# Experts' 176 inner rows split as 128 + 48 in place of 88 + 88, in a mixture-of-experts block on one core

## The chip, the cores and the metric

The kernel runs on one core of one Trainium2 chip. The metric is the device time of one execution in microseconds. The kernel before takes 553.01 us (median of 3 runs, 552.28 to 553.51).

## What is computed

For x of shape (8, 128, 256): a gated cross-attention with 16 heads adds to x; then a mixture of experts on the 8 x 128 = 1024 tokens of 256 numbers adds to it again. The second half, which the change concerns, is:

```python
scores = sigmoid(xf @ w_router)                       # 32 experts
combine = scores of the 6 chosen experts of each token, else 0
g = einsum('th,ehm->etm', xf, gate_w)                 # M = 176 inner rows per expert
u = einsum('th,ehm->etm', xf, up_w)
eo = einsum('etm,emh->eth', silu(g) * u, down_w)
routed = einsum('te,eth->th', combine, eo)
shared = (silu(xf @ sh_gate_w) * (xf @ sh_up_w)) @ sh_down_w   # 2 x 176 inner rows
out = x + tanh(g_ffn) * (routed + shared)
```

All is fp32. The kernel splits each fp32 factor of these products into a high and a low fp16 half and sums three fp16 products: high x high, high x low, low x high.

## The kernel before

All five engines run hand-written programs, with semaphores between them; there is no planner. Five stages follow one another.

**Attention** (0 to about 320 us) runs in nine periods, one batch each, in the order that the list TURNS gives. Beside it the weights of the 32 experts are prepared, four in a period. SyncE loads expert r + 4 (`load_expert`, L403 to L406: gate, up, down, 176 KB each) into `raw`. ACT (`scale_weights`, L661 on) writes 64 times the weight, rounded to fp16, into `pk`: gate and up at L666, down at L668. VectorE (`low_weights`, L1307 on) writes what is left, the low half, at L1311 and L1314. SyncE then, in this order, loads the next raw expert into the place that is free and stores `pk` to the table PACK in memory (L432 gate and up, L433 down). ACT may scale expert r only when the stores through r - 2 have landed. Before its first period SyncE issues four experts' loads, a fill of `rows_by_expert` with zeros (L413) and waits for that fill.

**Shared expert.** 16 units (8 batches, 2 halves of the 352 inner rows), `shared(i)` on each engine: gate/up products of unit i (`gate_up`, six fp16 products of 352 columns, L980), the turn of unit i - 1 (`turn`, L991), the down products of unit i - 2 (`down`, six products of 256 columns, L1004). Among the first units stand the last token transposes, router logits (L916), ranks and the counts of tokens per expert (L1039), for which VectorE waits to make the table of blocks (L1044 turns three of its columns). Between these, ACT evaluates silu and copies turned rows (high half), VectorE multiplies and subtracts (low half).

**Expert blocks.** Tokens are sorted by expert into at most 79 blocks of 128 rows. `step(b, ...)` on each engine does, on TensorE: the turn of the tokens of block b + 1 (L1058, four fp16 transposes), gate/up of block b (L1076, six products of 352 columns), the turn of block b - 1's h = silu(g) * u (L1088: two fp32 transposes of 88 columns of h), the down products of block b - 2 (L1096: six products of 256 columns; the contraction has 88 rows, for both halves c of the 176). ACT: the copy of turned tokens (L775), silu (L791), the high half of the turned h (L798). VectorE: h (L1458), the low half (L1466), the result (L1471). GpSimd scatters it to memory (L607). Steps 15 on run in a loop, eight blocks a turn. SyncE fetches the packed weights of an expert into a ring of eight places (`fetch_expert`, L441 and L444) once the last block that used the place is done.

**Sums.** The six rows of each token are read back (L470); for three batches TensorE adds them by 18 plain fp32 products with the identity (L1112, 256 columns), VectorE does the rest. Then the output is stored.

The attention sums L893 and L897 are plain fp32 products on four tiles of 32 stationary columns each, side by side (`tile_position=(0, 32 * g)`); L862 and L876 use tiles of 32 contraction rows.

Of the kernel before, what the change touches and what calls it, by code (L numbers as in the profile page):

```python
# [6 lines left out]
F16 = mybir.dt.float16  # L7
# [10 lines left out]
MH = M // 2  # L18
# [29 lines left out]
WD = 2 * 2 * T  # L48
# [34 lines left out]
def build(nc, x, ctx_in, g_xattn, g_ffn, Wq, bq, Wk, bk, Wv, bv, Wo, bo, w_router, corr_bias,  # L83
          gate_w, up_w, down_w, sh_gate_w, sh_up_w, sh_down_w, out):
    with ExitStack() as stack:
# [110 lines left out]
        D = pk[0:MH, :, WW:WX].rearrange("p b (c a n) -> p b c a n", c=2, a=2)  # L196
        sg = sb("sg", [128, 2, M])
        h = sb("h", [128, 2, M])
        hT = sb("hT", [MH, 2, 2, 2, 128], F16)
# [11 lines left out]
        bh = sb("bh", [128, 2, M])  # L211
        bhT = sb("bhT", [MH, 2, 2, 2, 128], F16)
# [179 lines left out]
        def _(sp):  # L392
# [25 lines left out]
            def period(kind, n):  # L418
# [3 lines left out]
                for i in range(4):  # L422
# [10 lines left out]
                    sp.dma_start(PACK[r, 0:MH, WW:], pk[0:MH, i % 2, WW:]).then_inc(stored, 16)  # L433
# [3 lines left out]
            def fetch_expert(e, u):  # L437
# [6 lines left out]
                sp.dma_start(ring_w[0:MH, WX * u + WW:WX * (u + 1)], PACK[e, 0:MH, WW:]).then_inc(downs_in, 16)  # L444
# [169 lines left out]
        def _(act):  # L614
# [46 lines left out]
            def scale_weights(r, i, kind):  # L661

                act.wait_ge(w_in[i], (r - i) * (48 // RAW) + 48)
# [4 lines left out]
                act.activation(D[:, i % 2, :, 0, :], draw[:, i, :, :], ACT.Copy, scale=WS).then_inc(d_hi, 1)  # L668
# [59 lines left out]
            def high(i, buf, fresh=False):  # L728
# [4 lines left out]
                act.activation(hT[:, buf, 0, :, :], ps[0:MH, HT_BANK[buf], 0:256].rearrange("p (c t) -> p c t", c=2),  # L733
# [48 lines left out]
            def step(b, j, u, given):  # L782
# [11 lines left out]
                if since(b, 1) and until(b - 1):  # L794
# [3 lines left out]
                    act.activation(bhT[:, 1 - buf, 0, :, :], ps[0:MH, 3 - buf, 0:256].rearrange("p (c t) -> p c t", c=2),  # L798
# [9 lines left out]
        def _(pe):  # L808
# [175 lines left out]

            def turn(i):
# [4 lines left out]
                for c in range(2):  # L990
                    last = pe.transpose(ps[0:MH, bank, 128 * c:128 * c + 128], h[:, buf, MH * c:MH * c + MH],  # L991
                                        ident[:, :])
                last.then_inc(hT_filled, 1)

            def down(i):
# [5 lines left out]
                n = 0  # L1001
                for c in range(2):
                    for a, w in ((0, 0), (0, 1), (1, 0)):
                        last = pe.matmul(ps[:, bank, 0:T], hT[:, par, a, c, :], D[:, par, c, w, :],  # L1004
                                         start=(par == 0 and n == 0), stop=(par == 1 and n == 5))
                        n += 1
                last.then_inc(y_done, 1)
# [57 lines left out]
            def step(b, j, u, given):  # L1065
# [19 lines left out]
                if since(b, 1) and until(b - 1):  # L1085
                    pe.wait_ge(bh_done, b)
                    for c in range(2):
                        last = pe.transpose(ps[0:MH, 3 - buf, 128 * c:128 * c + 128],  # L1088
                                            bh[:, 1 - buf, MH * c:MH * c + MH], ident[:, :])
                    last.then_inc(bhT_filled, 1)  # L1090
                if since(b, 2) and until(b - 2):
                    pe.wait_ge(bhT_done, b - 1)
                    n = 0
                    for c in range(2):
                        for a, w in ((0, 0), (0, 1), (1, 0)):
# [3 lines left out]
                            n += 1  # L1099
# [415 lines left out]
```

## Time and profile before

| | us |
|---|---|
| median of 3 runs | 553.01 |
| lowest, highest | 552.28, 553.51 |
| the profiled execution | 558.05 |
| its span, first to last instruction | 556.2 |
| busy: TensorE, VectorE, ACT, GpSimd | 404.9, 373.3, 257.6, 203.7 |

Times inside the profile are those of one execution, counted from its first instruction. PE is TensorE's matmuls, PEld its weight loads, DVE VectorE, ACT ScalarE, POOL GpSimd, SP SyncE; "q" behind a name is the engine's sequencer, which issues DMAs. Matmuls are pipelined: the duration of one is longer than its distance to the next.

### The profile page before, as it was taken

What the parts mean: (1) busy time and instruction counts of PE and PEld (TensorE: products, weight loads), DVE (VectorE), ACT (ScalarE), POOL (GpSimd) and SP (SyncE); (2) the same over time, 40 slices, a digit from 0 to 9 for tenths busy, and PEclk for the clock granted to TensorE, in tenths of its full rate; (3) what the DMA queues carried; (4) which work ended last, traced back from release to release, by engine and by line L of the source; (5) the groups of instructions that cost most, each with busy time, mean ns of one, the idle gap of its engine ahead of it and who ended that gap; (6) DMA issues with size and microseconds to landing.
All of it is one profiled execution on the core that took longest, in us unless ns stands there. A gap on an engine that the chain in (4) does not pass through costs nothing.

```text
span 556.2 us, 13021 instructions
## 1 busy us (share of the span) xinstructions
PE 404.9 (73%) x3567; PEld 262.9 (47%) x3568; DVE 373.3 (67%) x1010; ACT 257.6 (46%) x481; POOL 203.7 (37%) x351
## 2 busy tenths in 40 slices
PE   0553386675857838578384865989999999999994
PEld 0322243243433424334142343758777777777773
DVE  8273557769688788886978577636555555555567
ACT  1313353754436535365245432336665555556630
POOL 3230011311433504435222526205555555555560
PEclk9855677786686868777668688989999999999999
DMA  8965536242472442835435643955687888884486
GB/s 233 347 135 186 186 95 219 80 157 80 126 238 96 160 149 90 262 105 161 147 124 175 176 139 121 331 166 170 197 253 251 255 263 261 253 263 154 128 347 258
DMA packets 76733, 104.74 MB, mean 188 GB/s; under 512 B 12630, under 2 KB 57782, under 8 KB 76694
## 3 DMA queue, kind: packets, MB, share of 16 engines
q1 hardware_dynamic: 58038, 71.88, 41.9%
q10 hardware_dynamic: 12560, 14.16, 8.7%
q0 software_dynamic: 6096, 18.23, 8.7%
q8 instruction: 19, 0.31, 0.2%
q14 instruction: 20, 0.16, 0.1%
HBM read 57.33 MB, written 46.91 MB: 187 GB/s over the span
## 4 chain that ended last, share of the span: by engine, by line
PE 32%; DMA 24%; DVE 21%; issue 9%; SPq 7%; ACT 4%; POOL 1%; DVEq 1%; ACTq 0%; POOLq 0%
DMA wide<-split_weights 14%; PE ps L893 7%; DVE nmx L1205 6%; PE ps L897 6%; PE ps L1076 5%; DMA rows_by_expert<-filling 4%; PE ps L1096 3%; DMA wide<-picked_rows 3%; ACT wide L648 3%; DVE rD L1221 3%; SPq L454 2%; DMA split_weights<-pk 2%; PE ps L876 2%; PE ps L962 2%; PE ps L1058 1%
## 5 line engine op out<-in xcount | busy, mean ns | idle before, releaser
L1205 DVE TENSOR_REDUCE nmx<-ps 128x4 f32<-128x1024 f32 x64 | 76.7, 1220 | 27.9 <-PE ps L862 26.6
L1076 PE MATMUL ps<-wide,bxT 128*128 x474 | 85.1, 317 | 0.5 <-ACT bxT L775 0.5
L607 POOL DMA_INDIRECT picked_rows<-by,bid x79 | 78.1, 989 | 15.1 <-POOL tick L606 13.8
L1458 DVE SCALAR_TENSOR_TENSOR bh<-ps,bx,bsg 128x176 f32<-128x176 f32 x79 | 31.7, 401 | 68.6 <-ACT bsg L791 62.7
L648 ACT ACTIVATE wide<-ps 128x1024 f32<-128x1024 f32 x64 | 63.8, 1024 | 25.3 <-PE ps L876 25.0
L775 ACT ACTIVATE bxT<-ps 128x512 f16<-128x512 f16 x79 | 47.2, 597 | 41.3 <-PE ps L1058 26.2
L1096 PE MATMUL ps<-wide,bhT 88*128 x474 | 65.0, 273 | 0.2
L893 PE MATMUL ps<-wide,vM 128*32 128x256 f32 x512 | 52.7, 490 | 3.7 <-ACT wide L648 3.7
L563 POOL DMA_INDIRECT rows_by_expert<-pay,place x48 | 49.6, 1033 | 12.6 <-issue 11.7
L1076 PEld LDWEIGHTS ps<-wide,bxT 128*128 128x128 f16 x474 | 43.7, 99 | 17.5 <-issue 0.7
L897 PE MATMUL ps<-wide,onesM 128*32 128x256 f32 x512 | 51.1, 476 | 0.0
L510 POOL TENSOR_TENSOR qkl<-qk,qkh 128x512 f16<-128x512 f32 x8 | 9.2, 1153 | 108.5 <-DVE qkh L1189 108.5
L1096 PEld LDWEIGHTS ps<-wide,bhT 88*128 88x128 f16 x474 | 45.3, 98 | 6.5 <-issue 1.2
L876 PE MATMUL ps<-q2S,kB 32*128 32x256 f16 x256 | 27.5, 324 | 23.4 <-DVE nmx L1205 11.9
L606 POOL TENSOR_TENSOR tick<-zeros 128x1 f32<-128x1 f32 x79 | 14.5, 184 | 81.2 <-DVE by L1471 81.0
L862 PE MATMUL ps<-kS,qS 32*128 32x256 f16 x256 | 23.8, 309 | 23.1 <-ACT kS L638 13.4
L798 ACT ACTIVATE bhT<-ps 88x256 f16<-88x256 f32 x79 | 29.9, 379 | 20.8 <-issue 14.1
L1311 DVE SCALAR_TENSOR_TENSOR pk<-raw,pk 128x704 f16<-128x704 f32 x34 | 30.4, 895 | 11.5 <-ACT pk L666 10.1
L1466 DVE TENSOR_TENSOR bhT<-ps,bhT 88x256 f16<-88x256 f32 x79 | 33.2, 420 | 6.6 <-ACT bhT L798 2.5
L666 ACT ACTIVATE pk<-raw 128x704 f16<-128x704 f32 x34 | 27.1, 798 | 21.6 <-DMA split_weights<-pk 21.4
L627 ACT ACTIVATE qk<-ps,bias 128x256 f32<-128x256 f32 x16 | 6.7, 470 | 62.7 <-PE ps L825 62.7
L904 PE MATMUL ps<-ob,wT 128*128 128x256 f32 x16 | 8.7, 639 | 34.1 <-DVE nmx L1205 30.1
(218 smaller groups left out, 768.5 us busy)
## 6 DMA issues: line engine op xcount, KB each, us to landing
bx<-rows_by_expert ACTq DMA_DIRECT2D x72, 160.0 KB
split_weights<-pk SPq DMA_DIRECT2D x32, 352.0 KB
wide<-split_weights SPq DMA_DIRECT2D x32, 352.0 KB
raw<-in_L_ffn_gate_w SPq DMA_DIRECT2D x32, 176.0 KB
raw<-in_L_ffn_up_w SPq DMA_DIRECT2D x32, 176.0 KB
raw<-in_L_ffn_down_w SPq DMA_DIRECT2D x32, 176.0 KB
split_weights<-pk SPq DMA_DIRECT2D x32, 176.0 KB
wide<-split_weights SPq DMA_DIRECT2D x32, 176.0 KB
```

The costliest lines, as they stand in the source:

```text
L563: nc.gpsimd.indirect_dma_start(XS, bass.IndirectOffsetOnAxis(ap=place[:, par, k:k + 1], axis=0), pay[:, par, :], None).then_inc(sent[par], 16)
L607: nc.gpsimd.indirect_dma_start(PICKED, bass.IndirectOffsetOnAxis(ap=bid[:, j:j + 1], axis=0), by[:, j, :], None).then_inc(placed[j], 16)
L648: act.activation(Pb[:, u % NP, :, :, :], ring(f"B{u}").rearrange("p (i s t) -> p i s t", i=2, s=KT), ACT.Exp, scale=SCALE).then_inc(emptie ...
L775: act.activation(bxT[:, buf, :, :, :], ps[:, 6 + buf, :].bitcast(F16)[:, 0:512].rearrange("p (a k t) -> p a k t", a=2, k=KT), ACT.Copy).th ...
L876: last = pe.matmul(out[:, i, sc, :], kB[row:row + 32, J, 128 * sc:128 * sc + 128], q2S[row:row + 32, par, J, :], start=True, stop=True, ti ...
L893: pe.matmul(od(par)[rows, 0:T], vM[:, par, sc, J, rows], Pb[:, (2 * J + g // 2) % NP, g % 2, sc, :], start=first, stop=end, skip_group_che ...
L897: last = pe.matmul(od(par)[rows, T:2 * T], onesM[:, J, rows], Pb[:, (2 * J + g // 2) % NP, g % 2, sc, :], start=False, stop=end, skip_grou ...
L1076: last = pe.matmul(ps[:, buf, 0:2 * M], bxT[:, buf, a, k, :], ring_w[:, bass.ds(given[u] + (2 * k + w) * 2 * M, 2 * M)], start=(n == 0), s ...
L1096: last = pe.matmul(ps[:, 4 + buf, 0:T], bhT[:, buf, a, c, :], ring_w[0:MH, bass.ds(given[u - 2] + (WW + (2 * c + w) * T), T)], start=(n == ...
L1205: dve.tensor_reduce(nmx[:, :, J, 2 * pair:2 * pair + 2, ROW].rearrange("p c g -> p g c"), ring(f"A{u}").rearrange("p (i c s) -> p i c s", ...
L1458: dve.scalar_tensor_tensor(out=bh[:, buf, :], in0=ps[:, buf, M:2 * M], scalar=bx[:, j, bass.ds(expert + T, 1)], in1=bsg[:, buf, :], op0=AL ...
L1466: dve.tensor_tensor(bhT[:, 1 - buf, 1, :, :], ps[0:MH, 3 - buf, 0:256].rearrange("p (c t) -> p c t", c=2), bhT[:, 1 - buf, 0, :, :], ALU.s ...
```

## The change

The inner rows are split as 128 + 48. The tile h gets 192 columns (`MP`), of which 176 to 191 are zero. Its turn is three plain products with the identity, by a new function that the shared expert and the blocks both call: 128 columns into all partitions, and the last 64 columns twice, into the partitions 0 to 63 and 64 to 127. So the 48 rows (and 16 of zeros) stand in both halves of the partitions, and the low weights of the 48 (D[64:128, 2] of the packed weights) can be contracted in one product with the high weights (D[0:64, 2]): a full product h_high x (weight high, weight low). The five products are: 128 rows high x high, high x low, low x high; then 128 partitions for the 48, high x (high, low); then 64 partitions, low x high.

The raw down weights are loaded by three transfers (128 rows, and the 48 twice), so a load of an expert is five transfers, not three, and the semaphore counts change with it; the packed down weights have 3 x 256 columns on 128 partitions, not 4 x 256 on 88. The low down weights are two VectorE instructions. The memset of part of `pk` is replaced by one of the raw tails (128 partitions, 1024 columns). SyncE waits for the memsets ahead of its first expert load, and two memsets clear the columns 176 to 191 of h.

```diff
-WD = 2 * 2 * T
+WD = 3 * T
+MT = M - 128
+MP = 192
...
-        draw = raw[0:MH, RAW * KT * 2 * M:].rearrange("p (i c n) -> p i c n", i=RAW, c=2)
+        draw = raw[:, RAW * KT * 2 * M:].rearrange("p (c i n) -> p i c n", i=RAW, c=2)
+        draw_tails = raw[:, RAW * KT * 2 * M + RAW * T:]
...
-                sp.dma_start(draw[:, par, :, :], down.rearrange("(c p) n -> p c n", p=MH)).then_inc(w_in[par], 16)
-
+                sp.dma_start(draw[:, par, 0, :], down[0:128]).then_inc(w_in[par], 16)
+                for p in (0, 64):
+                    sp.dma_start(draw[p:p + MT, par, 1, :], down[128:M]).then_inc(w_in[par], 16)
+
+            sp.wait_ge(memsets, 11)
...
-                    sp.dma_start(PACK[r, 0:MH, WW:], pk[0:MH, i % 2, WW:]).then_inc(stored, 16)
+                    sp.dma_start(PACK[r, :, WW:], pk[:, i % 2, WW:]).then_inc(stored, 16)
...
+            def turn_hidden(dst, src):
+
+                pe.matmul(dst[:, 0:128], src[:, 0:128], ident[:, :], start=True, stop=True)
+                pe.matmul(dst[0:64, 128:256], src[:, 128:MP], ident[:, :], start=True, stop=True, skip_group_check=True,
+                          tile_position=(0, 0))
+                return pe.matmul(dst[64:128, 128:256], src[:, 128:MP], ident[:, :], start=True, stop=True,
+                                 skip_group_check=True, tile_position=(0, 64))
+
+            def down_products(dst, T_of, weight, start, stop):
+
+                both, rest = slice(0, 128), slice(0, 64)
+                terms = ((0, 0, both, 0), (0, 0, both, 1), (1, 0, both, 0), (0, 1, both, 2), (1, 1, rest, 2))
+                for n, (a, c, rows, w) in enumerate(terms):
+                    last = pe.matmul(dst, T_of[rows, a, c, :], weight(rows, w), start=(start and n == 0),
+                                     stop=(stop and n == 4))
+                return last
...
-                    for c in range(2):
-                        last = pe.transpose(ps[0:MH, 3 - buf, 128 * c:128 * c + 128],
-                                            bh[:, 1 - buf, MH * c:MH * c + MH], ident[:, :])
-                    last.then_inc(bhT_filled, 1)
+                    turn_hidden(ps[:, 3 - buf, 0:256], bh[:, 1 - buf, :]).then_inc(bhT_filled, 1)
...
-                    n = 0
-                    for c in range(2):
-                        for a, w in ((0, 0), (0, 1), (1, 0)):
-                            last = pe.matmul(ps[:, 4 + buf, 0:T], bhT[:, buf, a, c, :],
-                                             ring_w[0:MH, bass.ds(given[u - 2] + (WW + (2 * c + w) * T), T)],
-                                             start=(n == 0), stop=(n == 5))
-                            n += 1
-                    last.then_inc(by_filled, 1)
+                    down_products(ps[:, 4 + buf, 0:T], bhT[:, buf, :, :, :],
+                                  lambda rows, w: ring_w[rows, bass.ds(given[u - 2] + (WW + w * T), T)], True, True)\
+                        .then_inc(by_filled, 1)
...
-                dve.scalar_tensor_tensor(out=D[:, par, :, 1, :], in0=draw[:, i, :, :], scalar=WS,
-                                         in1=D[:, par, :, 0, :], op0=ALU.mult, op1=ALU.subtract).then_inc(w_lo, 1)
+                dve.scalar_tensor_tensor(out=D[:, par, 1, :], in0=draw[:, i, 0, :], scalar=WS, in1=D[:, par, 0, :],
+                                         op0=ALU.mult, op1=ALU.subtract)
+                dve.scalar_tensor_tensor(out=D[64:128, par, 2, :], in0=draw[64:128, i, 1, :], scalar=WS,
+                                         in1=D[64:128, par, 2, :], op0=ALU.mult, op1=ALU.subtract).then_inc(w_lo, 1)
```

`turn(i)` and `down(i)` of the shared expert call the same two functions.

## Rows read from the trace of the kernel before

**Rows 1.** The page, its parts 1 and 2: busy us, and tenths in 40 slices.
```profile
PE 404.9 (73%) x3567; PEld 262.9 (47%) x3568; DVE 373.3 (67%) x1010; ACT 257.6 (46%) x481; POOL 203.7 (37%) x351
PE   0553386675857838578384865989999999999994
```

**Rows 2.** Windows: busy us of each engine (instructions), clock, DMA share, GB/s.
```profile
14.00:16.00 2.00, 0.00 (x0) 0.00 (x0) 1.73 (x10) 0.04 (x1) 0.00 (x0) 1.00 1.18 253
...
60.00:320.00 260.00, 175.64 (x1736) 91.13 (x1740) 199.90 (x435) 127.56 (x181) 82.61 (x135) 0.74 0.46 146
...
370.00:526.00 156.00, 151.27 (x1310) 116.65 (x1311) 87.28 (x289) 92.85 (x219) 81.94 (x140) 0.99 0.73 222
```

**Rows 3.** Groups by line: out<-in, shapes, count | busy us, mean ns | idle before.
```profile
L1096 PE MATMUL ps<-wide,bhT 88*128 x474 | 65.0, 273 | 0.2
L1088 PE MATMUL ps<-ident,bh 128*88 128x128 f32 x158 | 30.7, 276 | 2.4 <-issue 1.9
...
L1311 DVE SCALAR_TENSOR_TENSOR pk<-raw,pk 128x704 f16<-128x704 f32 x34 | 30.4, 895 | 11.5 <-ACT pk L666 10.1 <-DVE ob L1222 1.0
L1314 DVE SCALAR_TENSOR_TENSOR pk<-raw,pk 88x512 f16<-88x512 f32 x34 | 26.0, 764 | 0.0
```

**Rows 4.** Line L1076: duration, first and last start; and TensorE's timeline, step 74.
```profile
L1076 PE MATMUL ps<-wide,bxT x474: 311/313/501, 370.6 to 535.7; 128*128 x158
...
525.24 1.06 PE L1076 MATMUL ps<-wide,bxT 128*128 x6
```

**Rows 5.** Timeline of TensorE, a steady block: start, length, count of merged records.
```profile
478.97 1.06 PE L1076 MATMUL ps<-wide,bxT 128*128 x6
479.87 0.38 PE L1088 MATMUL ps<-ident,bh 128*88 128x128 f32 x2
480.08 0.82 PE L1096 MATMUL ps<-wide,bhT 88*128 x6
...
480.97 1.06 PE L1076 MATMUL ps<-wide,bxT 128*128 x6
```

**Rows 6.** Timeline of TensorE, a block behind a turn of the loop.
```profile
452.31 1.06 PE L1076 MATMUL ps<-wide,bxT 128*128 x6
453.59 0.42 PE L1088 MATMUL ps<-ident,bh 128*88 128x128 f32 x2 [0.23 <-issue]
...
454.73 1.06 PE L1076 MATMUL ps<-wide,bxT 128*128 x6
```

**Rows 7.** Timeline of TensorE, plain fp32 products (L1044, L1112) and units behind L1044.
```profile
347.45 0.82 PE L1044 MATMUL ps<-ident,cols 128*1 128x128 f32 x6 [1.85 <-DVE tb L1417]
348.19 1.07 PE L980 MATMUL ps<-pk,xT 128*128 128x352 f16 x6
...
349.98 1.06 PE L980 MATMUL ps<-pk,xT 128*128 128x352 f16 x6
...
539.43 2.83 PE L1112 MATMUL ps<-raw,ident 128*128 128x256 f32 x12
```

**Rows 8.** Timeline of TensorE, the last attention sums on four tiles.
```profile
320.50 0.64 PE L893 MATMUL ps<-wide,vM 128*32 128x256 f32 x8
320.93 0.64 PE L897 MATMUL ps<-wide,onesM 128*32 128x256 f32 x8
321.50 1.07 PE L980 MATMUL ps<-pk,xT 128*128 128x352 f16 x6
```

**Rows 9.** Timelines of VectorE, SyncE and ACT in the first 60 us.
```profile
5.79 0.06 DVE L1129 MEMSET place_of<- 1x2 int32 x1
...
7.33 0.43 SPq L404 DMA_DIRECT2D raw<-in_L_ffn_gate_w  x1
...
46.09 0.79 ACT L666 ACTIVATE pk<-raw 128x704 f16<-128x704 f32 x1 [10.15 <-DMA split_weights<-pk]
```

**Rows 10.** The chain that ended last, near its end: start, us, what.
```profile
526.35 2.43 DMA picked_rows<-by,bid
...
548.36 2.87 PE ps L1112 x12
```

More of the change, by code:

```diff
@@ L17 @@
 NE, M = 32, 176
-MH = M // 2
 KT = T // 128
@@ L192, in build @@
         wraw = raw[:, 0:RAW * KT * 2 * M].rearrange("p (i k a m) -> p i k a m", i=RAW, k=KT, a=2)
-        draw = raw[0:MH, RAW * KT * 2 * M:].rearrange("p (i c n) -> p i c n", i=RAW, c=2)
+        draw = raw[:, RAW * KT * 2 * M:].rearrange("p (c i n) -> p i c n", i=RAW, c=2)
+        draw_tails = raw[:, RAW * KT * 2 * M + RAW * T:]
         pk = sb("pk", [128, 2, WX], F16)
         W = pk[:, :, 0:WW].rearrange("p b (k a m) -> p b k a m", k=KT, a=2)
-        D = pk[0:MH, :, WW:WX].rearrange("p b (c a n) -> p b c a n", c=2, a=2)
+        D = pk[:, :, WW:WX].rearrange("p b (c n) -> p b c n", c=3)
         sg = sb("sg", [128, 2, M])
-        h = sb("h", [128, 2, M])
-        hT = sb("hT", [MH, 2, 2, 2, 128], F16)
+        h = sb("h", [128, 2, MP])
+        hT = sb("hT", [128, 2, 2, 2, 128], F16)
         six = TOPK * T
@@ L210, in build @@
         bsg = sb("bsg", [128, 2, M])
-        bh = sb("bh", [128, 2, M])
-        bhT = sb("bhT", [MH, 2, 2, 2, 128], F16)
+        bh = sb("bh", [128, 2, MP])
+        bhT = sb("bhT", [128, 2, 2, 2, 128], F16)
         by = sb("by", [128, WB, T])
@@ L661, in scale_weights @@
             def scale_weights(r, i, kind):
-                act.wait_ge(w_in[i], (r - i) * (48 // RAW) + 48)
+                act.wait_ge(w_in[i], (r - i) * (80 // RAW) + 80)
                 if kind > 0 or i > 1:
@@ L667, in scale_weights @@
                                scale=WS).then_inc(w_hi, 1)
-                act.activation(D[:, i % 2, :, 0, :], draw[:, i, :, :], ACT.Copy, scale=WS).then_inc(d_hi, 1)
+                act.activation(D[:, i % 2, 0:3:2, :], draw[:, i, :, :], ACT.Copy, scale=WS).then_inc(d_hi, 1)
             def keep_tokens(n, kind):
@@ L989, in turn @@
                     pe.wait_ge(hT_lo, i - 1)
-                for c in range(2):
-                    last = pe.transpose(ps[0:MH, bank, 128 * c:128 * c + 128], h[:, buf, MH * c:MH * c + MH],
-                                        ident[:, :])
-                last.then_inc(hT_filled, 1)
+                turn_hidden(ps[:, bank, 0:256], h[:, buf, :]).then_inc(hT_filled, 1)
             def down(i):
@@ L1000, in down @@
                     pe.wait_ge(acc_done, k - 1)
-                n = 0
-                for c in range(2):
-                    for a, w in ((0, 0), (0, 1), (1, 0)):
-                        last = pe.matmul(ps[:, bank, 0:T], hT[:, par, a, c, :], D[:, par, c, w, :],
-                                         start=(par == 0 and n == 0), stop=(par == 1 and n == 5))
-                        n += 1
-                last.then_inc(y_done, 1)
+                down_products(ps[:, bank, 0:T], hT[:, par, :, :, :], lambda rows, w: D[rows, par, w, :],
+                              par == 0, par == 1).then_inc(y_done, 1)
             def shared(i):
@@ L1125, in _ @@
             dve.memset(ones16[:, :], 1.0).then_inc(memsets, 1)
-            dve.memset(pk[64:128, :, WW:WX], 0.0).then_inc(memsets, 1)
+            dve.memset(draw_tails, 0.0).then_inc(memsets, 1)
             dve.memset(delta[:, :, :], 0.0).then_inc(memsets, 1)
@@ L1136, in _ @@
             dve.memset(emsum[:, :], 0.0).then_inc(dp_step, 1)
+            for tile in (h, bh):
+                dve.memset(tile[:, :, M:MP], 0.0)
             dve.memset(group[:, 0, GROUPS:], TOP)
@@ L1378, in shared @@
                         dve.wait_ge(hT_filled, i - 1)
-                    dve.scalar_tensor_tensor(out=h[:, i % 2, :], in0=ps[:, GU_BANK[i % 2], M:2 * M], scalar=1.0 / WS,
+                    dve.scalar_tensor_tensor(out=h[:, i % 2, 0:M], in0=ps[:, GU_BANK[i % 2], M:2 * M], scalar=1.0 / WS,
                                              in1=sg[:, i % 2, :], op0=ALU.mult, op1=ALU.mult).then_inc(h_done, 1)
@@ L1456, in step @@
                     dve.wait_ge(bsilu_done, b + 1)
-                    dve.scalar_tensor_tensor(out=bh[:, buf, :], in0=ps[:, buf, M:2 * M],
+                    dve.scalar_tensor_tensor(out=bh[:, buf, 0:M], in0=ps[:, buf, M:2 * M],
                                              scalar=bx[:, j, bass.ds(expert + T, 1)], in1=bsg[:, buf, :],
```

15 lines of the change are left out of this document (5 added, 10 removed).

## The prediction

> **What bounds the kernel now.** I read the page first [rows 1]: TensorE is busy 73% of the span, but its row of tenths shows two kinds of time: 3 to 8 in the first 24 slices, 9 in nearly all behind slice 26. The windows by stage [rows 2] say it in numbers: from 370 to 526 us TensorE is busy 151.27 of 156 us at a granted clock of 0.99, the other engines at most 93 us, the DMA engines 0.73. From 60 to 320 no engine is full. So the expert blocks are TensorE's, and the change touches their products above all.
>
> The timeline of TensorE gives one block [rows 5]: 0.90 us of six gate/up products, 0.21 of two turns of h, 0.66 of six down products, the rest fp16 turns of x, next block 2.00 us later. Nothing is idle between. After each turn of the loop (8 blocks) about three blocks take 2.3 to 2.4 us [rows 6], with idle put down to "issue". The 79 blocks start between 370.6 and about 535 [rows 4]. The chain's end [rows 10] shows that not all count: from 526.35 it goes over the stores and reads of the picked rows, and the last sums start at 548.36 with a landing, though the first started at 539.43, behind the blocks [rows 7]. On the path are the 73 steps from 370.6 to 525.2 [rows 4]. The last six have cover: two lots of sums of 2.86 us fit between 542.6 and 548.36, and they now start at 539.43, so 3.2 us.
>
> **Durations.** Spacing is (length of a merged row less one duration) / (count less one). Transposing fp32 128 columns: 0.38 - 0.27 = 0.11 us, one record each ([rows 5], durations in [rows 3] and [rows 4]). A down product of 256 columns: (0.82 - 0.27)/5 = 0.11. Both take as long as their columns. That the contraction has 88 rows or 128 is no matter: gate/up products with 128 rows [rows 5] take (1.06 - 0.32)/5 = 0.148 for 352 columns, the same per column. So five products for six save 0.109 a block.
>
> The new turn is three plain matmuls against the identity, no longer transposes. A plain fp32 product is two records: the sums at the end are 18 products, six of them in a row with 12 records [rows 7], spaced (2.83 - 0.39)/11 = 0.222 for 256 columns, so a product of 128 columns costs 2 x 0.111 = 0.222. The first new product alone costs what both transposes did. The Trainium skill (TensorE: Matmul & The Clock Gate, Terms) says of transpose mode "4× faster for FP32"; the rows give 2 (0.222 against 0.109). By the page's factor each of the two lots of plain products would cost 0.44, not 0.22; that is a rival below, and the sum goes by the rows.
>
> The other two (64 columns of h each, into the lower and upper partitions) name tile positions. The nearest rows are the attention sums with four 32-column tiles [rows 8]: eight fp32 records of 256 columns in 0.43 us, where one after another they would take 8 x 0.222 = 1.78. So tiles next to each other run side by side, in two rounds. Two tiles of 128 columns: 2 x 0.111 = 0.222 if side by side, 0.444 if not. I take 0.222.
>
> **Changing how the array is divided** costs on its own. The lot ahead of L980 in [rows 8] takes 0.57 us instead of 0.43: up to 0.14 for leaving the tiles. The three products L1044 have one stationary column and name no tile; the full-width product behind starts 0.74 us later [rows 7], where six records at 0.109 make 0.65: 0.09. So also a narrow operand without a tile position changes the division. I take 0.095 (the row without side effects) and keep 0 and 0.14 as bounds. The Trainium skill (TensorEngine Tiling (Array Packing), Key Properties) says that changing the mode drains the engine, which names what these rows price. A block now has none of these changes; afterwards it has four: into and out of the two half-width tiles, and into and out of the fifth down product, which contracts 64 rows only (no row of before has 64; the single column of L1044 is the nearest). 4 x 0.095 = 0.38.
>
> **Sum per block.** Away: 0.218 + 0.109 = 0.327. Added: 0.222 + 0.222 + 0.38 = 0.824. Net +0.497 us, from 2.00 to about 2.50.
>
> **Blocks.** 73 x 0.497 = 36.3. The 73 steps take 525.2 - 370.6 = 154.6 us, so the slow ones hold 8.6 above 2.00 each. Their idle belongs to the sequencer and to weights landing, which a longer block gives time; I let 3.5 of it go: +33 us (bounds 28 and 36). No other engine is next: over the stage ACT, DVE and POOL are busy 93, 87 and 82 us for some 74 blocks [rows 2], at most 1.3 us each in 2.5. Weight fetches grow from 528 to 544 KB an expert; they wait less, as blocks get longer.
>
> **Shared expert** (same helpers, 16 units). Units 6 to 16 run back to back, 1.79 us from the first to the second [rows 7]: 11 x 0.497 = 5.5. Earlier ones have idle around them, but two sit ahead of what VectorE waits for: the logits and the counts, each with a turn and a down product ahead, at partly the lower clock (+0.8 each). About 0.6 is absorbed before the first block. +6.5 (bounds 4 and 8).
>
> **Start and attention.** SyncE issues five loads an expert, not three, at 0.43 us each [rows 9]; the down rows go twice for the 48 (224 for 176 KB), a packed store has 192 for 176 KB. The new wait for memsets ends where the row place_of does, 5.85 us, and SyncE comes there at 7.33 [rows 9]: nothing; if the memsets ended later, each us past 7.33 would show in full. The memset of the raw tail is as long as the one it replaces. Before the 19 us fill of rows_by_expert eight more issues stand: 3.4 us, if the DMA engines weren't backed up then; their share is 1.18 at 14 to 16 us [rows 2], so I take 1.5. In each period SyncE issues the loads before the store for which ACT's next scaling waits. That is on the path early (ACT is idle 10.15 us for it [rows 9], twice more before 60 us, for less); two issues and some bytes more: +0.95 three times. The low part of the down weights is two DVE instructions of 256 columns: its size follows from 764 ns for 512 columns and 895 for 704 [rows 3], 0.68 ns a column and a fixed 0.41 at most; as starts overlap ends I take a quarter of that for the second instruction: 0.1 x 34 = 3.4 of VectorE's time, 0.6 of it on the path. Sum 1.5 + 2.9 + 0.6 = +5.0 (bounds 1 and 11).
>
> The last six blocks (6 x 0.497 = 3.0, cover 3.2) and the two small memsets of h's padding (ahead of the fill's landing): nothing. All parts: 33 + 6.5 + 5 = +44.5.
>
> **The forecast.** The profiled run took 558.05 us with a span of 556.2; the median is 553.01, 5 less. Span 556.2 + 44.5 = 600.7; median **597.5 us**, 8% slower.
>
> **Rivals.**
> 1. The change doesn't divide the array where I think: the 64-row product runs in the full array, or part of the drains hides under weight loads. For: no row shows 64 rows. Against: L1044. Two changes go: (73 + 11) x 0.19 = -16, 581 us. Chance 0.2.
> 2. The halves run one after another, or a change costs 0.14: 84 x 0.222 = +18.6, 616 us. For: no row shows 64-column tiles. Against: [rows 8]. Chance 0.15.
> 3. A plain fp32 product of 128 columns costs four transposing ones here, 0.44 us: two lots of them, 84 x 0.43 = +36, 634 us. For: none of the plain rows at the upper level has 128 full-width columns. Against: [rows 7]. Chance 0.04. It is the rule of the page named above.
> 4. The clock: it is granted 0.99 over the blocks [rows 2], and the new changes put small holes everywhere. The lower level is half the upper one, where columns take twice as long; one block in ten at it adds 7 x 2.0 = 14: 612 us. Against: it held through blocks with idle between their products [rows 6]. Chance 0.04.
> 5. Not slower: a plain product's two passes each need half the array's time when the next is ready, so that the turn costs 0.222 in all and changes of division hide. The point is 0.327: below it the block gets shorter. Then 84 x -0.105 = -9, and +5 at the start: 549 us. Against: 12 records in 2.83 us [rows 7], which leave no overlap. Chance 0.05, of which 0.02 lands within 0.2%.
>
> **Chances.** The forecast as worked out has 0.52, with its own range 588 to 606 from the bounds above. To leave out no more than 0.2 the range takes in rival 1 and most of rival 2: 575 to 618. A difference under 0.2% (1.1 us) can't be told from none. Faster 0.03, same 0.02, slower 0.95.
>
> **What would show it.** Right: steady blocks of 2.5 us; the two half-width products as four records in two pairs; a 0.2 us step from the last of them to the first down product and around the fifth; TensorE still the chain from 375 to 565. Wrong: steady blocks at 2.3 (rival 1), 2.7 (rival 2), 2.0 or less (rival 5); first block not before 380 (start mis-sized) or before 376; PEclk tenths under 9 in the blocks (rival 4); ACT's waits for split_weights<-pk unchanged (start cost overrated).

## The result, and the profile after

| | before | after |
|---|---|---|
| median of 10 runs each, us | 554.17 (552.10 to 562.85) | 597.66 (590.15 to 599.76) |
| ratio, 95% interval | | 1.0748 (1.0692 to 1.0803) |
| the profiled execution, us | 558.05 | 597.29 |
| its span, us | 556.2 | 595.5 |

The changed kernel is 7.5% slower. The ratio leaves out the executions in a slower state, over 1.5% above the fastest of their kernel, and the medians hold all. The forecast of 597.5 us is met almost to the digit, but not by its own sum. The forecast let the time grow by 44.5 us. The medians differ by 43.5, the ratio makes it 41.5 (38.3 to 44.5), and the two profiled spans differ by 39.3. Several terms missed, some of them against each other, so the closeness is in part luck.

The page of the changed kernel: its head, TensorE's tenths, the chain's shares, two groups of TensorE and one of ACT.
```profile
span 595.5 us, 13664 instructions
...
PE 452.9 (76%) x3852; PEld 269.1 (45%) x3853; DVE 383.7 (64%) x1046; ACT 261.8 (44%) x481; POOL 203.3 (34%) x351
...
PE   0443575957768575766756799999999999999995
...
PE 56%; DVE 23%; issue 7%; DMA 5%; ACT 4%; SPq 4%; DVEq 0%; ACTq 0%
...
L1003 PE MATMUL ps<-wide,bhT 128*128 (+1 forms) x395 | 65.1, 276 | 0.3 <-DVE bhT L1476 0.3
...
L1003 PEld LDWEIGHTS ps<-wide,bhT 128*128 128x128 f16 (+1 forms) x395 | 31.7, 96 | 32.4 <-issue 30.5
...
L671 ACT ACTIVATE pk<-raw 128x704 f16<-128x704 f32 x34 | 27.1, 798 | 21.1 <-DMA split_weights<-pk 21.1
```
TensorE's busy time grows by 48 us against [rows 1]; VectorE's by 10, ACT's by 4, GpSimd's not at all. Its tenths are 9 from slice 24 to 39 without a gap. The chain that ended last now lies 56% on TensorE and 5% on DMA, where the page of before has 32% and 24%. Not all of that is the change: a second profile of the kernel before (e7) has 45% and 10%, without the fetches of weights that the first chain goes over. The end is different in both: in before it hangs on the picked rows [rows 10], after it goes over TensorE's products and then over VectorE's sums. The down products are 395 for 474 [rows 3], and yet TensorE is busy with them as long as it was (65.1 us for 65.0): there are holes between them now, and not all loads of their weights are ready ahead. The group's own idle time before loads, 30.5 us put down to "issue", is the first trace of that.

The windows of the stages of [rows 2], after: span, busy time of PE, PEld, DVE, ACT and POOL, granted clock, DMA share, GB/s.
```profile
60.00:320.00 260.00, 176.14 (x1766) 90.94 (x1766) 207.60 (x467) 128.68 (x181) 81.76 (x136) 0.74 0.49 157
370.00:526.00 156.00, 154.68 (x1250) 99.78 (x1248) 72.00 (x237) 77.54 (x179) 65.83 (x112) 0.99 0.66 196
```
In the blocks TensorE is now busy 154.68 of 156 us where it had been 151.27: almost nothing is left open. The clock is the same in both stages, 0.74 and 0.99, so none of the difference is the clock's.

A steady block in TensorE's timeline, to be held against [rows 5].
```profile
508.34 1.06 PE L1090 MATMUL ps<-wide,bxT 128*128 x6
509.24 0.38 PE L992 MATMUL ps<-ident,bh 128*128 128x128 f32 x2
509.55 0.32 PE L993 MATMUL ps<-ident,bh 128*64 128x128 f32 x1
509.56 0.32 PE L995 MATMUL ps<-ident,bh 128*64 128x128 f32 x1
509.71 0.27 PE L993 MATMUL ps<-ident,bh 128*64 128x128 f32 x1
509.72 0.27 PE L995 MATMUL ps<-ident,bh 128*64 128x128 f32 x1
509.93 0.82 PE L1003 MATMUL ps<-wide,bhT 128*128 x5
510.68 0.40 PE L1072 MATMUL ps<-ident,bx 128*128 128x128 f16 x4
510.91 1.06 PE L1090 MATMUL ps<-wide,bxT 128*128 x6
```
From 508.34 to 510.91 a block takes 2.57 us, where it took 2.00. The four records of the two halves stand in two pairs, 0.01 apart: side by side. The second record of the full-width product is due at 509.35 and would be followed at 509.46; the first pair starts at 509.55, 0.09 late. The pairs are 0.16 apart, not 0.11, and from the second pair to the down products there are 0.22.

The weight loads of the same block: they show why the first pair is long.
```profile
509.09 0.34 PEld L992 LDWEIGHTS ps<-ident,bh 128*128 128x128 f32 x2
509.55 0.13 PEld L993 LDWEIGHTS ps<-ident,bh 128*64 128x64 f32 x1
509.56 0.13 PEld L995 LDWEIGHTS ps<-ident,bh 128*64 128x64 f32 x1
509.61 0.14 PEld L993 LDWEIGHTS ps<-ident,bh 128*64 128x64 f32 x1
...
509.92 0.33 PEld L1003 LDWEIGHTS ps<-wide,bhT 128*128 128x128 f16 x4 [0.17 <-issue]
510.46 0.09 PEld L1003 LDWEIGHTS ps<-wide,bhT 64*128 64x128 f16 x1 [0.21 <-issue]
```
The load of the full-width product starts at 509.09, 0.15 ahead of its product. Each load behind a change of division (509.55, 509.92, 510.46) starts within 0.02 us of its product: it isn't drawn ahead. The first fp32 record behind such a change is also longer (0.32 us for 0.27), the first fp16 one hardly.

**Where the 39.3 us are**, from the starts of the same events in both traces:

| stretch | before, us | after, us | difference |
|---|---|---|---|
| start to the end of attention (VectorE's last reciprocal, L1221; after L1229) | 321.7 | 319.4 | -2.3 |
| from there to the last shared expert's product (368.18; 373.33) | 46.5 | 53.9 | +7.5 |
| from there to the first block's products (370.61; 375.23) | 2.4 | 1.9 | -0.5 |
| first to 74th block (525.24; 562.31) | 154.6 | 187.1 | +32.5 |
| from there to the end of the span | 31.0 | 33.2 | +2.2 |

### The profile page after: what moved, and what is told of

It is laid out like the page before. It is cut to its first block, busy times and chain, and to the rows that moved or that the text cites. A ratio compares the mean times of both kernels' runs of the same rounds, so it can differ in the third digit from the quotient of the medians.

```text
span 595.5 us, 13664 instructions
## 1 busy us (share of the span) xinstructions
PE 452.9 (76%) x3852; PEld 269.1 (45%) x3853; DVE 383.7 (64%) x1046; ACT 261.8 (44%) x481; POOL 203.3 (34%) x351
## 4 chain that ended last, share of the span: by engine, by line
PE 56%; DVE 23%; issue 7%; DMA 5%; ACT 4%; SPq 4%; DVEq 0%; ACTq 0%
PE ps L1090 12%; PE ps L1003 12%; DVE nmx L1213 6%; PE ps L993 6%; PE ps L898 5%; PE ps L1072 4%; PE ps L902 4%; PE ps L992 4%; DMA rows_by_expert<-filling 3%; ACT wide L653 3%; DVE rD L1229 2%; PE ps L985 2%; DMA split_weights<-pk 2%; PE ps L881 1%; PE ps L967 1%
## 5 line engine op out<-in xcount | busy, mean ns | idle before, releaser
L1003 PE MATMUL ps<-wide,bhT 128*128 (+1 forms) x395 | 65.1, 276 | 0.3 <-DVE bhT L1476 0.3
L898 PE MATMUL ps<-wide,vM 128*32 128x256 f32 x512 | 50.6, 473 | 3.3 <-ACT wide L653 3.3
L902 PE MATMUL ps<-wide,onesM 128*32 128x256 f32 x512 | 48.6, 454 | 0.0
L1003 PEld LDWEIGHTS ps<-wide,bhT 128*128 128x128 f16 (+1 forms) x395 | 31.7, 96 | 32.4 <-issue 30.5
L881 PE MATMUL ps<-q2S,kB 32*128 32x256 f16 x256 | 28.9, 337 | 21.5 <-DVE nmx L1213 10.8
L867 PE MATMUL ps<-kS,qS 32*128 32x256 f16 x256 | 25.7, 327 | 21.2 <-ACT kS L643 12.1
L803 ACT ACTIVATE bhT<-ps 128x256 f16<-128x256 f32 x79 | 30.3, 384 | 24.5 <-PE ps L995 24.5
L1476 DVE TENSOR_TENSOR bhT<-ps,bhT 128x256 f16<-128x256 f32 x79 | 33.6, 425 | 9.4 <-ACT bhT L803 3.4
L671 ACT ACTIVATE pk<-raw 128x704 f16<-128x704 f32 x34 | 27.1, 798 | 21.1 <-DMA split_weights<-pk 21.1
```

Source lines behind the costliest of these rows:

```text
L881: last = pe.matmul(out[:, i, sc, :], kB[row:row + 32, J, 128 * sc:128 * sc + 128], q2S[row:row + 32, par, J, :], start=True, stop=True, ti ...
L898: pe.matmul(od(par)[rows, 0:T], vM[:, par, sc, J, rows], Pb[:, (2 * J + g // 2) % NP, g % 2, sc, :], start=first, stop=end, skip_group_che ...
L902: last = pe.matmul(od(par)[rows, T:2 * T], onesM[:, J, rows], Pb[:, (2 * J + g // 2) % NP, g % 2, sc, :], start=False, stop=end, skip_grou ...
L1003: last = pe.matmul(dst, T_of[rows, a, c, :], weight(rows, w), start=(start and n == 0), stop=(stop and n == 4))
L1476: dve.tensor_tensor(bhT[:, 1 - buf, 1, :, :], ps[:, 3 - buf, 0:256].rearrange("p (c t) -> p c t", c=2), bhT[:, 1 - buf, 0, :, :], ALU.subt ...
```

## The experiments

The forecast's cost has four parts in a block (an fp32 product that no longer transposes, a pair of halves, two changes around the halves, two around the fifth product) and one at the start. The first three kernels undo the block's parts one after another; e5 and e6 take the disputed costs alone; e4, e7, e8 and e9 deal with the start, the spread between executions and the stalls. A step is the distance from one block's gate/up products to the next one's. Runs of before on the same chip had medians of 553.3 to 556.8 us.

**e1_full_fifth**: the fifth product contracts 128 rows.
```diff
-                terms = ((0, 0, both, 0), (0, 0, both, 1), (1, 0, both, 0), (0, 1, both, 2), (1, 1, rest, 2))
+                terms = ((0, 0, both, 0), (0, 0, both, 1), (1, 0, both, 0), (0, 1, both, 2), (1, 1, both, 2))
```


> The changed kernel with one edit: the fifth down product contracts all 128 partitions, not 64 (it adds low x low of the 48 rows, which is harmless). Theory: the 64-row product divides the array anew, and each entry and exit costs about 0.10 us; the steady step falls from 2.57 to 2.37 us, 79 steps and 16 units by 0.2 each, so about 18 us less: 579 us. Rival: what stands around the fifth product is its weights' load or the end of the accumulation, not the division; then the step stays at 2.57 and the time at 597.

**578.89 us** (578.25 to 580.08, 4 runs; before 556.75), ratio 1.0403 (1.0324 to 1.0481); span 576.4. TensorE's timeline of e1:
```profile
506.19 0.72 PE L1003 MATMUL ps<-wide,bhT 128*128 x5
506.74 0.39 PE L1072 MATMUL ps<-ident,bx 128*128 128x128 f16 x4
```
The five products and the step to what follows take 0.55 us, where after has 0.75; the step of a block is 2.36. With 64 rows the fifth product was no shorter; its two changes of division cost 0.21 us a block.

**e2_turn_full**: e1, and the first turn transposes again.
```diff
-                pe.matmul(dst[:, 0:128], src[:, 0:128], ident[:, :], start=True, stop=True)
+                pe.transpose(dst[:, 0:128], src[:, 0:128], ident[:, :])
```


> As e1_full_fifth, and the turn of the 128 columns is one transpose again instead of a plain fp32 product. Theory: a plain product is two records of 0.11 us where a transpose is one, so the step falls by another 0.11 to 2.26 us and the time to about 571, if no stalls behind the loop's turns come back (they were 8.6 us in the kernel before). Rival (plain products cost four transposes): 0.33 a step, 552 us.

**570.15 us** (561.63 to 572.28, 4 runs; before 556.75); span 568.1; step 2.25. TensorE's timeline of e2:
```profile
506.36 0.27 PE L992 MATMUL ps<-ident,bh 128*128 128x128 f32 x1
506.56 0.32 PE L993 MATMUL ps<-ident,bh 128*64 128x128 f32 x1
```
One record for two; the halves start 0.20 behind it, 0.31 behind it in after. The difference, 0.11, is the price of the plain fp32 form over the transposing one: twice the time, as the forecast had it from rows of sums.

**e3_no_tiles**: e2, and no halves: VectorE writes h's 48 columns a second time 64 columns further, and the second turn is one transposing product of 128 columns.
```diff
-MP = 192
+MP = 256
...
-                pe.matmul(dst[0:64, 128:256], src[:, 128:MP], ident[:, :], start=True, stop=True, skip_group_check=True,
-                          tile_position=(0, 0))
-                return pe.matmul(dst[64:128, 128:256], src[:, 128:MP], ident[:, :], start=True, stop=True,
-                                 skip_group_check=True, tile_position=(0, 64))
+                return pe.transpose(dst[:, 128:256], src[:, 128:MP], ident[:, :])
...
+                    dve.scalar_tensor_tensor(out=bh[:, buf, 192:192 + MT], in0=ps[:, buf, M + 128:2 * M],
+                                             scalar=bx[:, j, bass.ds(expert + T, 1)], in1=bsg[:, buf, 128:M],
```


> As e2_turn_full, and the 48 columns of h are written twice by VectorE (one more instruction a block), so that one transpose of 128 columns brings them into both halves of the partitions: no tile of the array is left. Theory: the step has 4 fp16 turns, 6 gate/up products, 2 transposes, 5 down products, 2.00 - 0.11 = 1.89 us; the stalls behind the loop's turns and the wait for weights stay, so of 73 x 0.11 = 8 us some 5 show: 549 us, faster than both kernels. Rival: the stalls or VectorE's second instruction take it back, 554 us.

**547.86 us** (540.22 to 552.5, 4 runs; before 556.75), ratio 0.9755 (0.9642 to 0.9868); span 547.6. TensorE's timeline of e3:
```profile
504.77 1.06 PE L1087 MATMUL ps<-wide,bxT 128*128 x6
505.66 0.27 PE L992 MATMUL ps<-ident,bh 128*128 128x128 f32 x1
505.77 0.27 PE L993 MATMUL ps<-ident,bh 128*128 128x128 f32 x1
505.88 0.71 PE L1000 MATMUL ps<-wide,bhT 128*128 x5
506.43 0.39 PE L1069 MATMUL ps<-ident,bx 128*128 128x128 f16 x4
506.65 1.06 PE L1087 MATMUL ps<-wide,bxT 128*128 x6
```
Products now start 0.11 apart throughout, and the step is 1.88. The halves went with 0.37: 0.11 by the form, 0.26 by two changes and the loads behind them. What is left of the change is one product in six less, and this kernel is faster than the one before (by 2.4%, at least 1.3). Only part of that is found in the profile: of the 8.9 us between the medians it puts 6.5 in the blocks, where 73 steps take 148.1 us for 154.6. The second write of h adds 20 us to VectorE's busy time (79 x 258 ns) and shows nowhere: TensorE is the bound.

**e5_one_half**: the changed kernel without the half that goes to partitions 64 to 127.
```diff
-                pe.matmul(dst[0:64, 128:256], src[:, 128:MP], ident[:, :], start=True, stop=True, skip_group_check=True,
-                          tile_position=(0, 0))
-                return pe.matmul(dst[64:128, 128:256], src[:, 128:MP], ident[:, :], start=True, stop=True,
-                                 skip_group_check=True, tile_position=(0, 64))
+                return pe.matmul(dst[0:64, 128:256], src[:, 128:MP], ident[:, :], start=True, stop=True,
+                                 skip_group_check=True, tile_position=(0, 0))
```


> The changed kernel without the product that brings the 48 columns into the partitions 64 to 127 (what stands there is left over, so the low x high part of the 48 weights is wrong). Theory: the two half-width products run side by side, so leaving one out saves the 0.01 us by which their starts differ: step 2.56 us. Rival (they run one after another): 2 x 0.11 less, 2.35. Second question, the rounds: in the changed kernel they are 0.16 us apart, where 128 columns of fp32 are 0.11 elsewhere. If one tile alone keeps 0.15 to 0.16, a half-width fp32 product has that distance by itself, most likely by its weights' load (0.136 us); if it falls to 0.11, the two tiles hold each other up.

One run: 601.04 us (before 553.26), span 599.2, step 2.56. TensorE's timeline of e5:
```profile
505.60 0.38 PE L992 MATMUL ps<-ident,bh 128*128 128x128 f32 x2
505.92 0.43 PE L993 MATMUL ps<-ident,bh 128*64 128x128 f32 x2
506.28 0.82 PE L1001 MATMUL ps<-wide,bhT 128*128 x5
```
One half costs as much as two, within 0.01: the pair does run side by side. And a half by itself keeps its two records 0.16 apart (0.43 - 0.27), so that distance isn't the two halves holding each other up. It stands beside the load that isn't drawn ahead; whether that load is its cause, or any fp32 product of half the width has it, no run separates.

**e6_narrow_last**: the kernel before, with the last of its six down products contracting 64 rows.
```diff
-                            last = pe.matmul(ps[:, 4 + buf, 0:T], bhT[:, buf, a, c, :],
-                                             ring_w[0:MH, bass.ds(given[u - 2] + (WW + (2 * c + w) * T), T)],
+                            rows = slice(0, 64 if n == 5 else MH)
+                            last = pe.matmul(ps[:, 4 + buf, 0:T], bhT[rows, buf, a, c, :],
+                                             ring_w[rows, bass.ds(given[u - 2] + (WW + (2 * c + w) * T), T)],
```


> The kernel before with one edit: the last of the six down products of a block contracts 64 rows, not 88 (the rest of that term is left out). The price of the array's division alone, without tiles named: steady step 2.00 + 2 x 0.10 = 2.20 us; the stalls behind the loop's turns (8.6 us) shrink with it, so 79 x 0.2 = 16 less some 5: span 566 to 570. Rival (a contraction of 64 rows costs nothing by itself): step 2.00 and a span of 555.

One run: 571.01 us (before 553.26), span 569.2, step 2.20. TensorE's timeline of e6:
```profile
508.01 0.92 PE L1097 MATMUL ps<-wide,bhT 88*128 x6
508.87 0.40 PE L1058 MATMUL ps<-ident,bx 128*128 128x128 f16 x4
```
The next product starts 0.86 behind the first down product, 0.66 before [rows 5]. With nothing else of the change in it, a 64-row operand costs 0.20 us: 0.10 a change. Work was taken away, and the kernel is 3% slower.

**e4_two_more_loads**: the kernel before with two more loads an expert on SyncE's queue.
```diff
+                for c in range(2):
+                    sp.dma_start(raw[MH:128, RAW * KT * 2 * M + (2 * par + c) * T:RAW * KT * 2 * M + (2 * par + c + 1) * T],
+                                 down[0:128 - MH]).then_inc(w_in[par], 16)
...
-                act.wait_ge(w_in[i], (r - i) * (48 // RAW) + 48)
+                act.wait_ge(w_in[i], (r - i) * (80 // RAW) + 80)
```


> The kernel before with two more loads for each expert (40 rows of the down weights, into partitions that nothing reads): the transfers of the change alone, 5 for 3, with near its bytes (80 KB more an expert, the change has 48). The forecast's step: +5 us for the start and the attention, 558 to 559. Rival, as the changed kernel's trace reads (its fill of rows_by_expert is issued 3 us later and lands no later): within 1 us of 554.

**558.85 us** (551.88 to 563.93, 10 runs) against 556.75 (549.94 to 561.57, 13 runs); ratio 0.9993 (0.9938 to 1.0049); span 554.6. No cost is seen in the time, though the medians stand 2 us apart and the interval reaches 3 us up and down, so that 2 or 3 of the forecast's 5 us stay open by this run. What waits for the fill of rows_by_expert is the next write (`rows_by_expert<-counts`). SyncE's rows in before, in e4 and in the changed kernel, the last with a row of ACT:
```profile
14.57 1.06 SPq L413 DMA_DIRECT2D rows_by_expert<-filling  x1
...
33.93 0.38 SPq L415 DMA_DIRECT2D rows_by_expert<-counts  x1
```
```profile
18.81 0.41 SPq L416 DMA_DIRECT2D rows_by_expert<-filling  x1
...
36.49 0.41 SPq L418 DMA_DIRECT2D rows_by_expert<-counts  x1
```
```profile
17.60 0.42 SPq L418 DMA_DIRECT2D rows_by_expert<-filling  x1
...
33.75 0.40 SPq L420 DMA_DIRECT2D rows_by_expert<-counts  x1
...
46.24 0.79 ACT L671 ACTIVATE pk<-raw 128x704 f16<-128x704 f32 x1 [9.45 <-DMA split_weights<-pk]
```
In the changed kernel the fill is issued at 17.60, 3.0 us later than before, behind eight more issues, and its landing is passed at 33.75, no later than before. So it is in all six profiles of the changed kernel and its variants (33.4 to 34.4 us, for 33.9 to 35.0 in the four with three loads an expert). ACT's scaling behind the store starts 0.15 us later than in [rows 9], with 9.45 us of idle for 10.15, and over all experts it waits 21.1 us for split_weights<-pk, where the page of before has 21.4. In e4, whose loads bring 80 KB more an expert and not 48, the landing is passed 2.6 us later (36.49), and ACT waits 32.6 us in all. Yet its attention ends at 319.5 us, as early as the others' do: no cost of this wait is seen there, though one execution can't exclude some us.

**e7_before_again**: the kernel before, unchanged, for how far two executions differ. (No edit.)

> The kernel before once more, for a second profile: how far the attention's end moves from one execution to the next. The first profile has its last division by the sums at 321.7 us, the changed kernel at 319.4. If this one lies as far off as that with the same program, the changed kernel's earlier end is no effect of the change. Expected 319 to 323 us; steady step 2.00.

553.68 us, span 551.9. The gate and up products' line in e7: shortest, median and longest ns, first and last start.
```profile
L1076 PE MATMUL ps<-wide,bxT x474: 311/313/501, 366.4 to 531.4; 128*128 x158
```
The first block of the same kernel starts at 366.4 here and at 370.6 in [rows 4], and from there both take the same time to the last (165.0 and 165.1 us). The attention of all kernels ended between 317.4 and 323.6 us, in no order of their edits (e7 the first, e8 the last, and both run the attention of before). With three loads an expert (before, e6, e7, e8) the ends have a mean of 321.5 us, with five (the other seven) 320.2. The profiled execution of before was one with a late attention: it took 4 us more than the median of ten, and e7, whose attention ended 4.3 us earlier, took 553.68. Each execution draws the length of its attention anew.

**e8_long_loop** and **e9_no_tiles_long_loop**: 16 blocks in a turn of the loop, in the kernel before and in e3.
```diff
-            rounds = (NB - (WB - 1) - first) // WB
+            turn = 2 * WB
+            rounds = (NB - (WB - 1) - first) // turn
...
-                steps(first, t * WB + first, WB)
+                steps(first, t * turn + first, turn)
...
```


> The kernel before with 16 blocks in a turn of the loop, not 8 (three turns for seven, the rest behind the loop). It asks what the 8.6 us above 2.00 us a step are. Theory: they belong to the loop's turns (TensorE's sequencer reaches the new turn late and the queue has run dry), so with 4 ends of a stretch for 8 about half of them goes: 550 us for 554. Rival (they come from the weights' transfers, whose rhythm is eight experts too): no change, 554.

> e3_no_tiles with the longer loop: the two together. Theory: 10.7 us stand above 1.88 us a step there, half of them go: 542 us where e3_no_tiles had 548. Rival: 548.

e8: **553.85 us** (547.32 to 561.92, 10 runs) against 554.72 (547.76 to 560.15, 13 runs), ratio 0.9978 (0.9919 to 1.0037): the time alone tells no difference, and the 550 expected weren't seen. Its block stage does tell one: 73 steps take 149.4 us for 154.6. The interval reaches 4.5 us down, so even these 5.2 us aren't found in the time; the profiled execution of e8 had a late attention (323.6), and where the gain goes in the others isn't known. A place where the loop of before would have turned, and this one doesn't, in TensorE's timeline of e8:
```profile
415.41 1.06 PE L1077 MATMUL ps<-wide,bxT 128*128 x6
417.41 1.06 PE L1077 MATMUL ps<-wide,bxT 128*128 x6
419.41 1.06 PE L1077 MATMUL ps<-wide,bxT 128*128 x6
```
and the next, where both turn:
```profile
433.38 1.06 PE L1077 MATMUL ps<-wide,bxT 128*128 x6
...
435.68 1.06 PE L1077 MATMUL ps<-wide,bxT 128*128 x6
436.99 0.41 PE L1089 MATMUL ps<-ident,bh 128*88 128x128 f32 x2 [0.25 <-issue]
...
438.13 1.06 PE L1077 MATMUL ps<-wide,bxT 128*128 x6
```
Two steps of 2.00, then 2.30 and 2.45 behind the turn. Slow blocks stand at three places 16 blocks apart (from 403, 433 and 466) and at none between, where before has seven, every 8 blocks: 3.4 us at three places and 8.6 at seven, 1.1 and 1.2 each. e9: **543.41 us** (540.76 to 546.13, 4 runs) against 554.72, ratio 0.983 (0.97 to 0.9961); its interval overlaps e3's, so which of the two is the faster stays open. Both beat the kernel before and the changed one.

All kernels by their block stage, from starts in TensorE's timelines; the last column is what 73 steps take beyond 73 steady ones:

| kernel | steady step | 73 steps, us | beyond |
|---|---|---|---|
| e3 | 1.88 | 148.1 | 10.9 |
| e9 (16 a turn) | 1.88 | 143.7 | 6.4 |
| before, e7, e4 | 2.00 | 154.6; 154.5; 154.6 | 8.6; 8.5; 8.6 |
| e8 (16 a turn) | 2.00 | 149.4 | 3.4 |
| e6 | 2.20 | 166.1 | 5.5 |
| e2 | 2.25 | 164.6 | 0.3 |
| e1 | 2.36 | 171.5 | -0.8 |
| e5 | 2.56 | 186.8 | -0.1 |
| after | 2.57 | 187.1 | -0.5 |

The last column is a net sum. The first steps of the kernels with the longer blocks are shorter than the steady ones, by 0.5 us in after and by 1.4 to 1.7 in e1 and e2. So what stands behind the loop's turns is 1.8 us in e2 (at seven places, 0.6 at the most) and 0.9 in e1, and nothing in after.

## Why the prediction was right or wrong

**The bound and the direction: right.** TensorE was the bound, and over the blocks nothing covers it: from e1 to after a block takes 0.21 more, 84 x 0.21 = 17.6, and the span 19.1 more. One reading ahead of the sum was wrong, and no term hangs on it: "Both take as long as their columns". The transposing fp32 product takes 0.11 us for 128 columns, the fp16 one 0.11 for 256, so fp32 costs twice as much a column.

**The parts of a block: three right, one too small.** The plain fp32 form costs 0.11 a product over transposing (e2); the halves run side by side (e5); a product less saves 0.11 (e3: 1.88 for 2.00). The term "4 x 0.095" missed: the changes were priced at 0.38 and cost 0.47, 0.21 around the fifth product (e1) and 0.26 around the halves (e3). The change itself is what L1044 in [rows 7] had said, 0.10 (0.09 into the halves, 0.11 out of them). What the term left out is the half-width product behind it: its two records are 0.16 apart and not 0.11, which is 0.05 more, beside weights that aren't loaded ahead. L1044's follower is fp16 and has no such distance. So the step came out at 2.57, not 2.50.

That changing how the array is divided drains TensorE is in the Trainium skill (TensorEngine Tiling (Array Packing), Key Properties); e1 and e6 agree that such a change costs time: 0.10 us at a granted clock of 0.99 and more. The Trainium skill (TensorE: Matmul & The Clock Gate, Step-by-step: what each phase is for) says that weight loads are pulled ahead of products in flight where the row groups don't conflict, or where the load goes to the background weight buffer. The loads here agree within a division, up to 0.15 us ahead; behind a change they start with their product. A change and a load that isn't ahead come together at each of these places, so the runs give the price of both, and don't tell a drain from a wait for the load. The Trainium skill (the same page, Terms) gives transposing mode a factor of 4 for fp32. Measured here it is 2: e2's transposing form is one record of 0.11 us, the plain one two. The measurement decides, and rival 3, made from that factor, is out.

**Blocks: +33 forecast, +32.5 measured, by two errors that cancel.** 73 x 0.57 = 41.6, not 36.3: 5.3 more. But the stalls behind the loop's turns didn't shrink by 3.5 of 8.6; they went altogether, and the first two steps are 0.5 shorter than steady ones (9.1 in all): 5.6 less. "I let 3.5 of it go" is the step that failed here; it was a choice with no row behind it. The table above and what stands under it show how it goes: the stalls fade as a block gets longer, from 8.6 us at 2.00 to 1.8 at 2.25 and none at 2.57. e8 shows that they belong to the turns of the loop: three places for seven, at nearly the same price each (1.1 and 1.2). What within a turn leaves TensorE's queue dry wasn't taken apart, nor why e6, with a step near e2's, keeps a slow block at each turn.

**Shared expert: +6.5 forecast, +7.0 measured** (7.5 less 0.5). The mechanism was right; the same term was too small. TensorE's timeline after, at the place of [rows 7]:
```profile
349.59 1.07 PE L985 MATMUL ps<-pk,xT 128*128 128x352 f16 x6
...
351.94 1.07 PE L985 MATMUL ps<-pk,xT 128*128 128x352 f16 x6
```
A unit takes 2.35 us where it took 1.79: 0.56, and 11 x 0.56 = 6.2 for 5.5. The two earlier units make the other 1.3 (1.6 forecast), and 0.5 is absorbed before the first block (0.6 forecast).

**Start and attention: +5.0 forecast, nothing seen, -2.3 between the two profiles.** None of its three terms is seen on the path. "I take 1.5" for the fill: issued 3.0 later, its landing was passed at the same time. "+0.95 three times" for the stores: ACT's wait is unchanged, which is the sign that the forecast itself had named. The low part of the down weights is mis-sized the other way: the two instructions take 33.4 us of VectorE's time where one took 26.0, 7.4 more and not 3.4, since each costs about 0.5 us. That doesn't show at attention's end either. The eleven profiles say the same as the two: seven with five loads an expert end attention at 320.2 us in the mean, four with three at 321.5. Between executions of the same attention these ends differ by up to 6 us, so the start can't be said to cost nothing to better than some 3 us. The first block starts at 375.23, before the 376 that the forecast had named as a sign of a mis-sized start. (Its own sum makes it 370.6 + 11.5 = 382, so the other bound of that sign, 380, doesn't fit the sum.)

**The last six blocks: 0 forecast, +2.2 measured.** The cover was sized by TensorE alone. TensorE's sums after, and VectorE's rows of the same stretch:
```profile
580.02 2.86 PE L1118 MATMUL ps<-raw,ident 128*128 128x256 f32 x12
...
585.31 2.75 PE L1118 MATMUL ps<-wide,ident 128*128 128x256 f32 x12
```
```profile
580.47 0.95 DVE L1496 TENSOR_TENSOR raw<-raw 128x768 f32<-128x768 f32 x1
...
590.87 0.95 DVE L1496 TENSOR_TENSOR ctxb<-ctxb 128x768 f32<-128x768 f32 x1
```
The waits for landings between the sums are gone, 3.2 us in all, as foreseen. But VectorE's own sums start only behind the blocks and come every 2.6 us (four steps in 10.4), to the end. That was late next. From the 74th block to the first sum there are now 17.7 us for 14.2 (+3.5), from there to the end 15.5 for 16.8 (-1.3).

**The sum against the median: met by luck.** To take off the 5 us by which the profiled execution of before lay above the median of three was right: it was a late one (e7). But the 44.5 added to the median had errors of both signs. Behind the attention the two profiles differ by 41.7 us (7.0 + 32.5 + 2.2), where the forecast had 39.5 (6.5 + 33 + 0); the 5.0 for the start weren't there. That is 44.5 for some 41.7, and the ratio gives 41.5. The rest is the draw of executions: the forecast started from a median of three, 553.01, where ten give 554.17, and the ten of after have a median of 597.66, 2 us above the mean of those that the ratio counts (595.6). That the two meet within 0.2 us is chance. It also means that 0.2% can't be told from none in this kernel: 10 and 13 runs still left an interval of half a per cent to either side (e4, e8).

**Rivals.** Rival 1 (no cost for the fifth) would be e1's kernel; e1 is 19 us below after, so it is out. Rival 2: the halves one after another is out by e5, 0.14 a change by e6 (0.10). Rival 4: the clock stays at 0.99. Rival 5's point, 0.327, is passed at once: the new turn alone with its changes costs 0.22 + 0.22 + 0.26.

## What to carry to other kernels

On a TensorE-bound path count the changes of how the array is divided as if they were products: here each costs about as much as a 256-column fp16 product (0.10 for 0.11), and one operand of 64 rows among full-size ones makes two of them without naming a tile. Fewer products paid here only where none was left at half the size: padding the 48 rows by a second write on an engine with room (e3) gives the saving that splitting them had lost. Before a stall is let go "in part" or a cover is called enough, look for what sets it, and for the next engine in line: the first of these terms had no row behind it, the second was sized by one engine alone, and both missed.

## What the hardware showed that I hadn't expected

- Weight loads are not drawn ahead across a change of division: they start within 0.02 us of their product, where those of other products start 0.05 to 0.15 us ahead. The half-width fp32 product there has its two records 0.16 us apart, where full-width ones have 0.11.
- What follows a loop's turn costs TensorE about 1.2 us (8.6 at seven places) in the kernel before, whose block is 2.00 long. With five down products it is 1.8 us in all at 2.25 and nothing at 2.57; e6, with six, still has 5.5 beyond its steady steps at 2.20.
- A 5 MB fill issued 3.0 us later landed no later (33.75 for 33.93). With more bytes ahead of it, in e4, it did (36.49).
